# Forming the first level of a blocked inverse on VectorE instead of TensorE, with the queues of ScalarE and VectorE reordered around it

**Profiler page.** How to read it: one execution, slowest core, us unless ns; L and a number is a source line. 1 busy time by engine, 2 the same in 40 slices (tenths; PEclk the granted TensorE clock), 3 DMA queues, 4 the chain that set the end, 5 groups by cost and what they waited for, 6 DMA issues and landing times.

```text
span 1200.7 us, 21458 instructions
## 1 busy us (share of the span) xinstructions
PE 1176.4 (98%) x7016; PEld 1027.6 (86%) x7016; DVE 911.1 (76%) x1859; ACT 679.3 (57%) x1466; POOL 579.5 (48%) x629
## 2 busy tenths in 40 slices
PE   6899999999999999999999999999999999999998
PEld 5788888888888888888888888888888888888886
DVE  8867877778877778777778777788777787777874
ACT  7655555654566555556555565555565555655553
POOL 2644455535444545455454545454554445553534
PEclk9999999999999999999999999999999999999999
DMA  5111110111101111101111001111011111011000
GB/s 195 36 44 54 44 54 18 44 52 48 48 20 51 44 52 44 52 17 52 44 52 44 33 37 44 52 44 52 17 52 44 52 44 45 25 44 52 26 35 36
DMA packets 29796, 55.39 MB, mean 46 GB/s; under 512 B 2384, under 2 KB 3024, under 8 KB 29776
## 3 DMA queue, kind: packets, MB, share of 16 engines
q1 hardware_dynamic: 28800, 54.53, 12.5%
q10 hardware_dynamic: 976, 0.60, 0.2%
HBM read 38.35 MB, written 16.78 MB: 46 GB/s over the span
## 4 chain that ended last, share of the span: by engine, by line
PE 72%; DVE 19%; issue 7%; ACT 1%; DVEq 0%; POOL 0%; POOLq 0%; ACTq 0%
PE f_ps L1222 43%; DVE mix L916 8%; PE y_ps L1222 8%; PE s_ps L1460 6%; PE a_ps L1222 4%; DVE act L916 3%; DVE g L1043 3%; PE x_ps L1399 2%; PE f_ps L1256 2%; PE b_ps L1429 2%; DVE xkT_lo L832 2%; DVE ypick L1005 1%; PE a_ps L1394 1%; PE b_ps L1366 1%; PE a_ps L1366 1%
## 5 line engine op out<-in xcount | busy, mean ns | idle before, releaser
L1005 DVE TENSOR_TENSOR ypick<-x_ps,pick 128x256 f32<-128x256 f32 x192 | 80.8, 421 | 210.9 <-PE x_ps L1399 210.8
L419 POOL TENSOR_TENSOR v_lo<-v,v_hi 128x512 fp32r<-128x512 f32 x64 | 82.6, 1291 | 200.7 <-ACT v_hi L528 200.7
L434 POOL TENSOR_TENSOR actT_lo<-act,actT_hi 128x512 fp32r<-128x512 f32 x64 | 92.1, 1440 | 171.5 <-ACT actT_hi L661 170.4
L528 ACT ACTIVATE turn<-a_ps 128x256 f32<-128x256 f32 x192 | 73.1, 381 | 173.7 <-PE a_ps L1394 173.7
L1222 PE MATMUL f_ps<-xkT_hi,wfk_lo 128*128 128x256 f32 x512 | 151.6, 296 | 0.0
L1222 PE MATMUL f_ps<-xkT_lo,wfk_hi 128*128 128x256 f32 x512 | 144.6, 283 | 0.0
L1222 PE MATMUL f_ps<-xkT_hi,wfk_hi 128*128 128x256 f32 x512 | 144.5, 282 | 0.0
L916 DVE SCALAR_TENSOR_TENSOR mix<-xt,rest_mu,mix 128x256 f32<-128x256 f32 x128 | 142.3, 1152 | 0.8 <-ACT mix L528 0.8
L440 POOL TENSOR_TENSOR o<-o,g 128x512 f32<-128x512 f32 x62 | 85.5, 1379 | 98.2 <-DVE o L1056 98.2
L1222 PE MATMUL f_ps<-wr_hi,xrT_lo 128*128 128x512 f32 x256 | 112.6, 440 | 0.0
L1222 PE MATMUL f_ps<-wv_hi,xnT_lo 128*128 128x512 f32 x256 | 108.2, 423 | 4.0 <-DVE g L1043 1.1
(11 more groups left out here) (206 smaller groups left out, 3454.8 us busy)
## 6 DMA issues: line engine op xcount, KB each, us to landing
x_in<-x SPq DMA_DIRECT2D x32, 512.0 KB, 3.3
x_res<-x SPq DMA_DIRECT2D x32, 512.0 KB, 4.1
out<-o SPq DMA_DIRECT2D x64, 256.0 KB, 2.0
stage<-Wv_t SPq DMA_DIRECT2D x2, 512.0 KB, 7.4
g<-Wfk_t SPq DMA_DIRECT2D x2, 512.0 KB, 10.8
x_res<-Wfv_t SPq DMA_DIRECT2D x2, 512.0 KB, 13.8
gate_r<-Wr_t SPq DMA_DIRECT2D x1, 512.0 KB, 11.7
o<-Wr_t SPq DMA_DIRECT2D x1, 512.0 KB, 12.6
```

The source lines that it names most:

```text
L419: nc.gpsimd.tensor_tensor(v[t.par][1][:, j], v32, v[t.par][0][:, j].bitcast(F32), ALU.subtract).then_inc(v_lo, 1)
L434: nc.gpsimd.tensor_tensor(actT[1][:, half], act32[:, half], actT[0][:, half].bitcast(F32), ALU.subtract).then_inc(act_lo, 1)
L528: return nc.scalar.activation(out_, in_, ACT.Copy, **kw)
L1005: V.tensor_tensor(ypick, x_ps[:, 0:C].unsqueeze(1).to_broadcast([P, 2, C]), pick[:, i - 1], ALU.mult).then_inc(picked, 1)
```

**Old kernel.**

| | before |
|---|---|
| measured, median of 3 | 1202.28 us |
| profiled execution | 1202.5 us, span 1200.7 us |
| PE busy | 1176.4 us (98%), 7016 matmuls |
| PE weight loads | 1027.6 us (86%) |
| VectorE busy | 911.1 us (76%) |
| ScalarE busy | 679.3 us (57%) |
| GpSimd busy | 579.5 us (48%) |
| mean granted TensorE clock | 0.998 |
| chain that ended last | PE 72%, VectorE 19%, issue 7% |

**Task.**

```python
xn = layernorm(x)                                  # x: 2 x 4096 x 512
h = layernorm(xn) * gamma + beta
keys, values, queries = h @ Wk.T + bk, h @ Wv.T + bv, h @ Wq.T + bq   # 64, 512, 64 wide
def step(W, (q, k, v)):                            # one token after another, W: 512 x 64
    y = W @ q
    W = W - 0.01 * outer(W @ k - v, k)
s = xn + ys
xr, xk = mu * xn + (1 - mu) * xn_shifted           # mu_r, mu_k
f = sigmoid(xr @ W_r.T) * (square(relu(xk @ W_k.T)) @ W_v.T)
out = x + s * silu(f)
```

**Change tried.** Before, VectorE added the two masked triangles, cut the first level's entries out, and PE made `x_ps` out of their transpose (`z[:, 0]` against `ident`) and the identity. Now a second mask, `near`, takes the first level's entries out of the opposite triangle of each product, so they are already transposed; VectorE adds them and the identity, picks the first factors from the sum in SBUF, and PE copies the sum into `x_ps` right before the first couplings. The cut of levels 2 to 6 is an operation of its own (`masked_rest`), later in VectorE's queue. On VectorE `gated_mix(t, 1)` now stands ahead of `gate_mix(n, 1)`, `key_mix(n, 1)` is split around `pick_factors(t, 6)`, and `s_low(p, 1)` comes later. On ScalarE `gate_high` and `silu_mix` of the second half go into the next step, behind `kq_copy`, and some others change places. At the start PE repeats its zeroing matmuls, 7 times before the first transposes and twice after the bias.

```diff
...
@@ -677,7 +682,9 @@
                 p, n = t + -1, t + 1
                 if main:
                     kq_copy(t)
-                if prev:
+                    gate_high(t, 1)
+                if prev:
+                    silu_mix(p, 1)
                     t_high(p)
                 if main:
                     kqT_copy(t, 0)
@@ -705,34 +712,29 @@
                 if main:
                     relu(t, 1)
                     turned_blocks(t, 3)
+                    squared(t, 1)
                 if nxt:
                     key_part(n)
+                if main:
+                    turned_blocks(t, 4)
                 if prev:
                     s_high(p, 1)
+                if main:
+                    tanh_r(t, 0)
                 if nxt:
                     xn_high(n)
-                if main:
-                    turned_blocks(t, 4)
-                    squared(t, 1)
-                if nxt:
                     key_high(n, 0)
                 if main:
-                    tanh_r(t, 0)
                     turned_blocks(t, 5)
-                if main:
                     tanh_r(t, 1)
                 if nxt:
                     key_high(n, 1)
-                if nxt:
                     gate_part(n)
                 if main:
                     turned_blocks(t, 6)
                     silu_mix(t, 0)
                 if nxt:
                     gate_high(n, 0)
-                    gate_high(n, 1)
-                if main:
-                    silu_mix(t, 1)
 
             def first_step(t):
                 n = t + 1
...
@@ -909,13 +911,14 @@
                 dve.wait_ge(xnT_hi, n.nth(1, 1))
                 rest(xnT[1], xt[:, :, 1:TT + 1], xnT[0]).then_inc(xnT_lo, 1)
 
-            def mixed(n, m, mu, part, own, made):
+            def mixed(n, m, mu, part, own, made, chunks=None):
 
                 dve.wait_ge(part, n.nth(1, 1))
-                for c in range(m * HC, (m + 1) * HC):
+                for c in chunks or range(m * HC, (m + 1) * HC):
                     last = V.scalar_tensor_tensor(own[:, c], xt[:, c, 0:TT], rest_mu[:, mu, c:c + 1], own[:, c],
                                                   ALU.mult, ALU.add)
-                last.then_inc(made, 1)
+                if c == (m + 1) * HC - 1:
+                    last.then_inc(made, 1)
 
             def low(n, m, own, dst, hi, lo):
 
@@ -923,12 +926,12 @@
                 dve.wait_ge(hi, n.nth(2, m + 1))
                 rest(dst[1][:, part], own[:, part], dst[0][:, part]).then_inc(lo, 1)
 
-            def key_mix(n, m):
+            def key_mix(n, m, chunks=None):
                 if m == 0:
                     dve.wait_ge(xt_first, n.nth(1, 1))
                     if isinstance(n.pair, int) and n.off < 1:
                         dve.wait_ge(rest_done, 1)
-                mixed(n, m, 1, xk_part, mix, xk_mix)
+                mixed(n, m, 1, xk_part, mix, xk_mix, chunks)
 
             def key_low(n, m):
                 low(n, m, mix, xkT, xk_hi, xk_lo)
@@ -978,6 +981,7 @@
                 if t.off == 0:
                     dve.wait_ge(consts, 1)
                     dve.wait_ge(same_done, 2)
+                    dve.wait_ge(near_done, 1)
                     dve.wait_ge(bias_mm, 2)
                 src = a_ps.rearrange("p (j k q) -> p j k q", j=J, k=2)
                 if t.off == 0:
@@ -986,22 +990,30 @@
                 if not (isinstance(t.pair, int) and t.off < 1):
                     dve.wait_ge(t_lo, t.nth(1, 0))
                 V.scalar_tensor_tensor(ypick, keys, -LR, strict, ALU.mult, ALU.mult).then_inc(z_parts, 1)
+                V.scalar_tensor_tensor(turn, keys, -LR, near, ALU.mult, ALU.mult).then_inc(near_parts, 1)
                 V.tensor_tensor(at32, queries, strict[:, 1].unsqueeze(1).to_broadcast([P, J, C]),
                                 ALU.mult).then_inc(at_ev, 1)
+                dve.wait_ge(near_parts, t.nth(1, 1))
+                V.tensor_tensor(z[:, 0], turn[:, 0], turn[:, 1], ALU.add).then_inc(seed_sum, 1)
                 dve.wait_ge(z_parts, t.nth(1, 1))
-                V.tensor_tensor(turn[:, 0], ypick[:, 0], ypick[:, 1], ALU.add).then_inc(z_done, 1)
+                dve.wait_ge(seed_sum, t.nth(1, 1))
+                V.tensor_tensor(z_sum, ypick[:, 0], ypick[:, 1], ALU.add).then_inc(z_done, 1)
+                V.tensor_tensor(z[:, 0], z[:, 0], ident, ALU.add).then_inc(seeded, 1)
                 dve.wait_ge(z_done, t.nth(1, 1))
-                V.tensor_tensor(z[:, 0:2], turn[:, 0].unsqueeze(1).to_broadcast([P, 2, C]), couple[:, 0:2],
-                                ALU.mult).then_inc(z_begun, 1)
-                V.tensor_tensor(z[:, 2:LEVELS + 1], turn[:, 0].unsqueeze(1).to_broadcast([P, LEVELS - 1, C]),
+                V.tensor_tensor(z[:, 1], z_sum, couple[:, 1], ALU.mult).then_inc(z_begun, 1)
+                dve.wait_ge(seeded, t.nth(1, 1))
+                V.tensor_tensor(ypick, z[:, 0].unsqueeze(1).to_broadcast([P, 2, C]), pick[:, 0],
+                                ALU.mult).then_inc(picked, 1)
+
+            def masked_rest(t):
+
+                dve.wait_ge(z_done, t.nth(1, 1))
+                V.tensor_tensor(z[:, 2:LEVELS + 1], z_sum.unsqueeze(1).to_broadcast([P, LEVELS - 1, C]),
                                 couple[:, 2:LEVELS + 1], ALU.mult).then_inc(z_cut, 1)
 
             def pick_factors(t, i):
 
-                if i == 1:
-                    dve.wait_ge(y0_mm, t.nth(1, 1))
-                else:
-                    dve.wait_ge(x_up, t.nth(LEVELS, i - 1))
+                dve.wait_ge(x_up, t.nth(LEVELS, i - 1))
                 V.tensor_tensor(ypick, x_ps[:, 0:C].unsqueeze(1).to_broadcast([P, 2, C]), pick[:, i - 1],
                                 ALU.mult).then_inc(picked, 1)
 
@@ -1087,15 +1099,16 @@
                 if main and not begun:
                     masked(t)
                     v_rows(t, 1)
-                if main:
-                    pick_factors(t, 1)
                 if begun:
+                    masked_rest(t)
                     stats(n)
                     gate_mix(t, 0)
                     gate_mix(t, 1)
                     pick_factors(t, 2)
                 if prev:
                     qg_low(p)
+                if main and not begun:
+                    masked_rest(t)
                 if main:
                     gate_low(t, 0)
                     gate_low(t, 1)
@@ -1117,29 +1130,37 @@
                 if main:
                     pick_factors(t, 4)
                 if prev:
-                    s_low(p, 1)
                     y_added(p, 1)
                 if nxt:
                     key_mix(n, 0)
                 if main:
                     pick_factors(t, 5)
+                if prev:
+                    s_low(p, 1)
                 if nxt:
-                    key_mix(n, 1)
+                    key_mix(n, 1, (CC - 2,))
                 if main:
                     pick_factors(t, 6)
                 if nxt:
+                    key_mix(n, 1, (CC - 1,))
                     key_low(n, 0)
                 if main:
                     gated_mix(t, 0)
                 if nxt:
                     key_low(n, 1)
                     gate_mix(n, 0)
+                if main:
+                    gated_mix(t, 1)
+                if nxt:
                     gate_mix(n, 1)
-                if main:
-                    gated_mix(t, 1)
 
             first = Tile(0, 0)
             block_masks()
+            dve.wait_ge(consts, 1)
+            dve.wait_ge(same_done, 2)
+            for j in range(J):
+                last = V.tensor_tensor(near[:, j], couple[:, 0], strict[:, 1 - j], ALU.mult)
+            last.then_inc(near_done, 1)
             dve.wait_ge(cols_ld, 16)
             V.tensor_copy(beta_b, cols[:, 1].unsqueeze(2).to_broadcast([P, CC, P])).then_inc(beta_bc, 1)
             stats(first)
...
@@ -1376,18 +1397,13 @@
                     last = mm(dst, kqT[:, j, 2], both, False, True)
                 last.then_inc(g_mm, 1)
 
-            def first_blocks(t):
-
-                pe.wait_ge(z_begun, t.nth(1, 1))
-                nc.tensor.matmul(x_ps[:, 0:C], z[:, 0], ident, start=True, stop=False, skip_group_check=True)
-                nc.tensor.matmul(x_ps[:, 0:C], ident_r, ident_r, start=False, stop=False,
-                                 skip_group_check=True).then_inc(y0_mm, 1)
-
             def couple_blocks(t, i):
 
                 pe.wait_ge(picked, t.nth(LEVELS, i))
                 if i == 1:
                     pe.wait_ge(at_ev, t.nth(1, 1))
+                    pe.wait_ge(z_begun, t.nth(1, 1))
+                    nc.tensor.matmul(x_ps[:, 0:C], ident, z[:, 0], start=True, stop=False, skip_group_check=True)
                 if i == 2:
                     pe.wait_ge(z_cut, t.nth(1, 1))
                 mm(a_ps[:, 0:C], z[:, i], ypick[:, 0], True, True)
...
@@ -1628,13 +1641,18 @@
                 kv_half(t, 1, 0)
                 kv_half(t, 1, 1)
 
+            def zero_states(times):
```

(23 more changed lines are left out.)

**Predicted.** The prediction took PE, busy 98% of the span, to bound the kernel. Its terms summed as 1202.3 - 3.5 (first level) - 11.5 (swap) - 1.3 (start) = 1186.0; it stated 1186.5 us, range 1181 to 1193.

**After the run.** Run time stayed within half a per cent, up by 0.26%.

The changed kernel takes 1204.66 us (median of 12 runs, 1203.69 to 1205.16), the kernel before 1202.2 us beside it. The ratio is 1.0026, with a 95% interval of 1.0017 to 1.0034: slower by a quarter of a per cent. The 12 times of the kernel before lie in two groups, 1199.67 to 1200.85 and 1202.17 to 1202.99 us, and its profiled execution took 1202.5 us, so its medians can differ by more than a small change is worth; the ratios are taken over all runs. The profiled execution of the changed kernel has a span of 1202.6 us against 1200.7 us.

What follows compares the result with a forecast made beforehand.

Steps and rivals of the forecast that it cites:

- the swap on VectorE: Steady steps: gating product ahead of the second gate mix ends PE's stall before the value projection, 0.37 x 31 = 11.5 us.
- PE's work on the first level: Inverse's first level: one float32 matmul, 0.22 us, replaces a pair costing about 0.33 us; saves 0.11 us a step, 3.5 us.
- The estimate that VectorE has the first picks ready in time: Inverse's first level: VectorE's chain gives the picked factors near 618.6, before PE wants them near 619.7.
- The start: Kernel start: dummy matmuls fill PE's wait and raise the clock sooner, 1 to 2 us, less 0.3 us for masks.
- The added masks: Kernel start: the added masks on VectorE cost 0.3 us.
- The way to the other side: Steady steps: longer VectorE chain delays first couplings or PE's path by 0.6 us, 19 us back; chance of slower 0.04.
- the lower clock: First projection: 0.41 us a matmul, one per 0.21 us, against 0.28 later, was taken as PE at a lower clock.

**Why the prediction was wrong.**

The prediction was 1186.5 us with a range of 1181 to 1193; 1204.66 us were measured.

**The step that failed** was that the swap on VectorE removes a stall of 0.37 us a step and so gives 11.5 us. The stall was real and went away. But it was read by itself: PE waited for VectorE at two points close together, first for the gating product, then for the masked inverse, and one unbroken stretch of VectorE's queue fed both. The second mix of the gate's input and the statistics of the next tile changed places with nothing; they still stood ahead of the masking of the inverse. With the swap alone the kernel took 1200.57 us against 1202.19 (ratio 0.9994, interval 0.9985 to 1.0003), and PE's distance from the key transposes (`kq_by_rows`) to the transpose of the inverse grew by 0.41 us, about the 0.40 us that the value projection had gained. What the second wait would be after the first had gone could have been read beforehand: VectorE began the masking at 609.41, straight behind the statistics, with no idle time before it, and PE's transpose followed at 609.86, just 0.29 us behind its predecessor.

**The main cause of the outcome** is therefore that VectorE's work between the fourth doubling (PE adds the fourth level's product to `x_ps`) and the masking of the inverse paces every step, before and after, and that the change does not shorten it. What shows it is the opposite edit: with the statistics moved behind the masking, the changed kernel took 1185.59 us, 19 us less, and PE's 0.82 us of waiting at the transpose was gone. In the kernel before, the same edit and the swap together gave 1186.02 us; the statistics alone gave 1196.34 us (the kernel before took 1200.93 us beside these two), and the swap alone nothing that can be measured. Each edit removes one of two waits that lie in a row. The new first level is not needed for the gain, and with both waits gone it added nothing that shows (steps of 36.03 us with it, 35.99 without).

**Why it became slower and not just equal.** The way on PE from the transpose to the next fourth doubling got shorter by 0.09 us, but VectorE's stretch got longer by 0.19 us (11.91 to 12.10). The reorderings other than the swap did that, as the stretch kept its 11.90 us with the swap alone and with the new first level alone. Between the fifth and the sixth pick (VectorE's cuts of factors from `x_ps` behind the fourth and fifth doubling) it lost 0.61 us (3.94 to 3.33), behind the sixth pick it gained 0.80 us (7.07 to 7.87), and one of the two key mixes now stands there; it took 1.04 us beside a GpSimd operation. With the state's low part (0.60 us) made ahead of the fifth pick again, and its high part earlier on ScalarE, the changed kernel took 1194.79 us and the stretch 11.79 us. So the places of these two operations, with GpSimd's operations that they shift the mixes against, cost about 10 us. The key mix by itself, put back ahead of the sixth pick, was not tried; how the 0.80 us divides between it and the shifted collisions is read from durations and not shown by a run.

**What held.** PE's work on the first level was put at 0.11 us less a step; with the new first level alone the step fell from 36.58 to 36.48 us and the kernel took 1200.26 us against 1202.19 (ratio 0.9989, interval 0.998 to 0.9998). The estimate that VectorE has the first picks ready in time held as well, though they ended at 619.14 and not at 618.6; PE used them at 620.45.

**The start** was put at a gain of 1.3 us, and the second tile did begin at 56.43 us against 57.93. But that is a comparison with the start that the trace of the kernel before happened to have. The step read from it, slow matmuls in the first key projection that the zeroing matmuls would make fast, is not shown: in the traces of five kernels without the added zeroing matmuls that projection ran at 0.21 us a matmul three times and at 0.12 us twice, and with the swap alone, one of the two, the second tile began at 56.39 us, just as early as in the changed kernel. What the zeroing matmuls did is seen ahead of it: the eight transposes took 1.09 us and not 1.97, in all three traces with them and in none of the five without. That was paid back. The added masks were put at 0.3 us and put the first projection off by 0.47 us with the new first level alone (14.74 against 14.27), and with that level PE waited 5.3 us for a pick in the first tile (before, 1.5 and 1.6 us for two), which the prediction had at nothing; from the first projection to the second tile's, both at the fast pace, it took 43.4 us against 42.1 with the swap alone.

**The way to the other side** was named at about 1205 us, through a VectorE chain that gets too long by 0.6 us a step. The size of the time fits, the mechanism only in part: the chain that forms the first picks was not late; the stretch at the other end of the step was, by 0.19 us, and the rest was a gain that never came.

The wait of 0.40 us was also badly seen in the profile, where the ends of matmuls are modelled. The list of waits of the kernel before shows 1.1 us for it in all its steps together, because the doubling's two passes are drawn 0.39 us long while the next matmul can start 0.14 us after them. The Trainium skill, in Perfetto Trace Analysis, section Tensor Engine Instruction (MATMUL, LD_WEIGHTS), says that TensorE's end times are computed by the profiler and not observed; this trace agrees, 0.51 us from start to start against 0.14 without the wait, and hardly any idle time shown. Such a wait is seen only from start to start.

**What to carry to other kernels.**

When a wait is about to be removed, look for the next wait on the same two engines and ask whether the same stretch of queue feeds it; only work that leaves the stretch ahead of the last wait gives time, and a swap inside it gives none. Draw the ring (which event on PE frees VectorE's stretch, which event ends it) and measure its two parts start to start in each kernel, because a PE that looks 98% busy can be paced by an engine that is 76% busy. Two edits that each give little may together give much, so try the second before dropping the first.

**What the runs showed of the hardware.**

A VectorE operation of two SBUF inputs (`scalar_tensor_tensor`, 128x256) takes 0.48 us when it starts 0.15 us ahead of a GpSimd `tensor_tensor` on 128x1024, and 2.33 us when it starts 0.16 us behind it, ending 0.28 us after GpSimd's operation does (638.65 and 638.37). GpSimd's operation took 2.40 and 2.21 us. So where 0.3 us decided which of the two began first, it decided over 1.85 us of VectorE's time. The Trainium skill, in SBUF — State Buffer, section Who interferes with whom, says that a VectorE instruction with two SBUF inputs contends with a GpSimd instruction that reads SBUF, and that the order of issue decides who blocks; the two traces agree, with 0.48 against 2.33 us. Such meetings shifted when one operation of 0.60 us was moved: the sum of the two key mixes behind the fifth pick went from 3.37 to 1.22 us.

In the first tile the same seems to happen on a larger scale. The four mixes of the gate's input, 0.47 us each in the steady tiles, took 3.47 us together before and 6.01 us in the changed kernel, where PE waited 5.3 us for the pick behind them:

```profile
35.02 3.47 DVE L916 SCALAR_TENSOR_TENSOR act<-xt,rest_mu,act 128x256 f32<-128x256 f32 x4
31.73 6.01 DVE L918 SCALAR_TENSOR_TENSOR act<-xt,rest_mu,act 128x256 f32<-128x256 f32 x4
38.13 0.79 PE L1243 MATMUL a_ps<-ypick,z 128*128 128x128 f32 x2 [5.28 <-DVE ypick L1017]
```

GpSimd worked beside them in both kernels, and the 6.01 us come with the new first level alone (6.02); that GpSimd is the cause is read from the times and was not tested.

In the kernel before, the first key projection's matmuls of 256 columns came one per 0.21 us, and in the changed kernel one per 0.12 us. The granted clock reads 1.00 from 14 to 17 us in both traces, so the pace there can't be read from that record; the prediction called it the lower clock from the durations alone. Where the record does read 0.57, from 41 to 45 us of the kernel before, matmuls are slow as well. The start of a program can also differ from one execution to the next: of the traces without the added zeroing matmuls, the kernel before and the two kernels made from it with the statistics later had 0.21 us there, the swap alone and the new first level alone had 0.12 us. With the swap alone PE had the same matmuls ahead of it, started within 0.02 us of those of the kernel before. The slow pace costs about 1.5 us, an estimate from the transposes of queries and keys that PE reached 10.9 us after the projection's start before and 9.4 us after it with the swap alone. This is close to the distance between the two groups of times of the kernel before, 1200.8 and 1202.3 us in the median, but its faster group was not profiled, so that this is their cause is not shown.
